# q and k computed by column, with the pair swap of the rotation done by DMA

## The edit

q and k now come out of TensorE with channels on partitions: the weights are the stationary operand, the transposed x-hat (512 tokens) moves, and ScalarE adds the bias in the eviction. Two DMAs for each of q and k write a copy with neighbouring partitions exchanged, and the rotation is three operations of 128 x 512 for each of q and k, on the same engines as before (GpSimd, VectorE in batch 0). The cosine and sine tables are widened on GpSimd and transposed once at the start. v alone is computed by token. The stages lie at other steps, small loads of the tables move from SyncE's queue to ScalarE's, and WARM loses eight matmuls.

```diff
-    ("xT2", 0, -54), ("qkv", 0, -53), ("qkv", 1, -53), ("qkv", 2, -51), ("qkv", 3, -49),
-    ("rope", 0, -47), ("rope", 1, -46), ("rope", 2, -45), ("rope", 3, -43),
-    ("kT", 0, -40), ("kSplit", 0, -40), ("qT", 0, -38), ("qSplit", 0, -38),
+    ("xT2", 0, -54), ("kT", 0, -53), ("swapK", 0, -52), ("qT", 0, -51), ("swapQ", 0, -50), ("v", 0, -49),
+    ("ropeK", 0, -50), ("ropeK", 1, -49), ("ropeK", 2, -48), ("kSplit", 0, -47),
+    ("ropeQ", 0, -46), ("ropeQ", 1, -45), ("ropeQ", 2, -44), ("qSplit", 0, -43),
...
-WARM = {("gate1", 0, 0): 2, ("xT2", 0, 0): 6, ("kT", 0, 0): 5, ("xT3", B - 1, 0): 6, ("gate2", B - 1, 0): 2}
+WARM = {("gate1", 0, 0): 2, ("xT2", 0, 0): 3, ("xT3", B - 1, 0): 6, ("gate2", B - 1, 0): 2}
...
             what, b, x = st
-            qk = qkv[b % 2][:, :, 0:2 * C]
...
+            k = what[-1].lower()
             if x == 0:
                 if b == 0:
-                    eng.wait_ge(tables_in, 16 * 4)
-                    eng.wait_ge(dequantized, 2)
-                wait_read(eng, ("qkv", b, 3))
-                ns.tensor_tensor(qk, qk, b_qkv[:, 0:2 * C].unsqueeze(1).broadcast_to([P, T, 2 * C]),
-                                 ALU.add).then_inc(rope_part, 1)
+                    eng.wait_ge(tables_ready, 2)
+                wait_read(eng, (f"{k}T", b, 0))
+
+                wait(eng, split_ready[k], b)
+                ns.tensor_tensor(whole[k][:], plain[k][:], cosT[:], ALU.mult).then_inc(rope_part[k], 1)
             elif x == 1:
...
+                eng.wait_ge(plain_swapped[k], 32 * (b + 1))
+                ns.tensor_tensor(swapped[k][:], swapped[k][:], sinT[:], ALU.mult).then_inc(rope_part[k], 1)
             else:
-                eng.wait_ge(rope_part, 4 * b + 4)
-                ns.tensor_tensor(rot_a[:], rot_a[:], rot_b[:], ALU.add).then_inc(rot_ready, 1)
+                eng.wait_ge(rope_part[k], 3 * b + 2)
+                ns.tensor_tensor(whole[k][:], whole[k][:], swapped[k][:], ALU.add).then_inc(rope_part[k], 1)
...
+                elif what in ("swapK", "swapQ"):
+                    k = what[-1].lower()
+                    wait_read(sp, (f"{k}T", b, 0))
+
+                    wait(sp, rope_part[k], 3 * b)
+                    for e in range(2):
+                        sp.dma_start(swapped[k][e:P:2, :], plain[k][1 - e:P:2, :]).then_inc(plain_swapped[k], 16)
...
+                elif what in ("kT", "qT"):
+                    k = what[0]
+                    wait_dense(act, st)
+                    if b == 0:
+                        act.wait_ge(dequantized, 2)
+
+                    wait(act, rope_part[k], 3 * b)
+                    wait(act, plain_swapped[k], 32 * b)
+                    nc.scalar.activation(plain[k][:], dense_ps[bank(st)][:], ACT.Identity,
+                                         bias=b_col[:, "qk".index(k):"qk".index(k) + 1]).then_inc(dense_read[bank(st)], 1)
...
-                elif what == "qkv":
+                elif what == "v":
                     wait_dense(act, st)
...
-                    nc.scalar.copy(qkv[b % 2][:, x, :], dense_ps[bank(st)][:, 0:3 * C]).then_inc(dense_read[bank(st)], 1)
+
+                    wait(act, v_ready, b - 1)
+                    nc.scalar.copy(flat(v_rows[b % 2]), dense_ps[bank(st)][:]).then_inc(dense_read[bank(st)], 1)
...
+                if st == ("xT2", 0, 0):
+
+                    pe.wait_ge(tables_wide, 2)
+                    for src, dst in zip(wide, (pv_ps, max_ps[2])):
+                        for t in range(T):
+                            ins = nc.tensor.transpose(dst[:, tile(t)], src[:, tile(t)], ident[:])
+                        ins.then_inc(tables_T, 1)
...
                 elif what in ("kT", "qT"):
-                    pe.wait_ge(rot_ready, b + 1)
+                    if what == "kT":
+                        wait_read(pe, ("xT2", b, 0))
                     at = 0 if what == "qT" else C
-                    transposes(st, lambda t: rot_a[:, t, at:at + C])
+                    nc.tensor.matmul(dense_ps[k][:], w_qkvT[:, at:at + C], xT_2[:],
+                                     start=True, stop=True).then_inc(dense_ready, 1)
...
-                elif what == "qkv":
-                    if x == 0:
-                        wait_read(pe, ("xT2", b, 0))
-                    nc.tensor.matmul(dense_ps[k][:, 0:3 * C], xT_2[:, tile(x)], w_qkvT[:],
-                                     start=True, stop=True).then_inc(dense_ready, 1)
+                elif what == "v":
+                    for t in range(T):
+                        ins = nc.tensor.matmul(dense_ps[k][:, tile(t)], xT_2[:, tile(t)], w_qkvT[:, 2 * C:3 * C],
+                                               start=True, stop=True)
+                    ins.then_inc(dense_ready, 1)
```

More of the change, by code:

```diff
@@ L65 @@
 ] + [("pv", 4 * g + t, 8 * g + 2 * t + 2) for g in range(GROUPS) for t in range(T)]
-SECOND = {"xT2": 9, "qkv": 9, "rope": 9, "kT": 9, "kSplit": 9, "qT": 9, "qSplit": 9, "vAug": 9, "place": 5}
-ON_DVE = {("norm1", 0), ("split1", 0), ("norm2", 0), ("rope", 0), ("kSplit", 0), ("qSplit", 0),
+SECOND = {"xT2": 9, "kT": 9, "swapK": 9, "qT": 9, "swapQ": 9, "v": 9, "ropeK": 9, "kSplit": 9, "ropeQ": 9, "qSplit": 9,
+          "vAug": 9, "place": 5}
+ON_DVE = {("norm1", 0), ("split1", 0), ("norm2", 0), ("ropeK", 0), ("kSplit", 0), ("ropeQ", 0), ("qSplit", 0),
           ("norm3", B - 1), ("split3", B - 1)}
@@ L98 @@
 PLAN = plan()
-WARM = {("gate1", 0, 0): 2, ("xT2", 0, 0): 6, ("kT", 0, 0): 5, ("xT3", B - 1, 0): 6, ("gate2", B - 1, 0): 2}
-DENSE_USERS = ("maxT", "oT", "xT1", "xT2", "xT3", "kT", "qT", "attnT", "proj", "down1", "down2", "qkv",
+WARM = {("gate1", 0, 0): 2, ("xT2", 0, 0): 3, ("xT3", B - 1, 0): 6, ("gate2", B - 1, 0): 2}
+DENSE_USERS = ("maxT", "oT", "xT1", "xT2", "xT3", "kT", "qT", "attnT", "proj", "down1", "down2", "v",
                "gate1", "gate2", "up1", "up2")
@@ L148, in macaron_layer @@
         rows_qkv = probs[:, 3, 0, :]
+        wide = [probs[:, 0, k, :] for k in range(2)]
+        cosT = sb("cosT", [P, L])
+        sinT = sb("sinT", [P, L])
         w_hi = {k: sb(f"w_{k}_hi", [P, HID], F32R) for k in ("gate", "up")}
@@ L153, in macaron_layer @@
         w_projT = sb("w_projT", [P, C])
-        b_qkv = sb("b_qkv", [P, 3 * C])
+        b_v = sb("b_v", [P, C])
+        b_col = sb("b_col", [P, 2])
         b_proj = sb("b_proj", [P, C])
@@ L175, in macaron_layer @@
         hid = sb("hid", [P, J, L])
-        qkv = [sb(f"qkv{k}", [P, T, 3 * C]) for k in range(2)]
-        rot_a = sb("rot_a", [P, T, 2 * C])
-        rot_b = sb("rot_b", [P, T, 2 * C])
+        plain = {k: sb(f"{k}_plain", [P, L]) for k in "kq"}
+        swapped = {k: sb(f"{k}_swapped", [P, L]) for k in "kq"}
+        v_rows = [sb(f"v_rows{k}", [P, T, C]) for k in range(2)]
         operand = {k: [sb(f"{k}_op{n}", [P, GROUPS, L], F32R) for n in range(2)] for k in "qk"}
@@ L219, in macaron_layer @@
         res_ready = sem("res_ready")
-        rope_part = sem("rope_part")
-        rot_ready = sem("rot_ready")
+        tables_wide = sem("tables_wide")
+        tables_T = sem("tables_T")
+        tables_ready = sem("tables_ready")
+        plain_swapped = {k: sem(f"plain_swapped_{k}") for k in "kq"}
+        rope_part = {k: sem(f"rope_part_{k}") for k in "kq"}
         placed = [sem(f"placed{g}") for g in range(GROUPS)]
@@ L304, in split @@
             k = what[-1] if what in ("split1", "split3") else what[0]
-            wait_read(eng, (f"xT{k}" if k in "13" else f"{k}T", b, 0))
-            if k in "kq":
+            if k in "13":
+                wait_read(eng, (f"xT{k}", b, 0))
+            else:
+                eng.wait_ge(rope_part[k], 3 * (b + 1))
                 for g in range(GROUPS):
@@ L316, in rope @@
             what, b, x = st
-            qk = qkv[b % 2][:, :, 0:2 * C]
-            src = qk.rearrange("p t (h d) -> p t h d", d=D)
-            ra = rot_a[:].rearrange("p t (h d) -> p t h d", d=D)
-            rb = rot_b[:].rearrange("p t (h d) -> p t h d", d=D)
+            k = what[-1].lower()
             if x == 0:
                 if b == 0:
-                    eng.wait_ge(tables_in, 16 * 4)
-                    eng.wait_ge(dequantized, 2)
-                wait_read(eng, ("qkv", b, 3))
-                ns.tensor_tensor(qk, qk, b_qkv[:, 0:2 * C].unsqueeze(1).broadcast_to([P, T, 2 * C]),
-                                 ALU.add).then_inc(rope_part, 1)
-            elif x == 1:
[L329 to L340, removed]
-            else:
-                eng.wait_ge(rope_part, 4 * b + 4)
-                ns.tensor_tensor(rot_a[:], rot_a[:], rot_b[:], ALU.add).then_inc(rot_ready, 1)
+                    eng.wait_ge(tables_ready, 2)
+                wait_read(eng, (f"{k}T", b, 0))
+                wait(eng, split_ready[k], b)
+                ns.tensor_tensor(whole[k][:], plain[k][:], cosT[:], ALU.mult).then_inc(rope_part[k], 1)
+            elif x == 1:
+                eng.wait_ge(plain_swapped[k], 32 * (b + 1))
```

(49 more changed lines are left out.)

## The computation

```python
def apply_rotary(x, cos, sin):
    x1 = x[..., ::2]
    x2 = x[..., 1::2]
    x_rot = jnp.stack((-x2, x1), axis=-1).reshape(x.shape)
    return x * cos + x_rot * sin

def _L0_attn_ref(x, qkv_w, qkv_b, proj_w, proj_b):
    qkv = x @ qkv_w.T + qkv_b
    qkv = qkv.reshape(B, L, 3, H, D).transpose(2, 0, 3, 1, 4)
    q, k, v = (qkv[0], qkv[1], qkv[2])
    q = apply_rotary(q, cos, sin)
    k = apply_rotary(k, cos, sin)
    attn = softmax(einsum('bhqd,bhkd->bhqk', q, k) * scale)
    out = einsum('bhqk,bhkd->bhqd', attn, v)
    return out.transpose(0, 2, 1, 3).reshape(B, L, C) @ proj_w.T + proj_b

x = x + 0.5 * ffn(layernorm(x))      # silu(x wg.T) * (x wu.T), then wd
x = x + attn(layernorm(x))
x = x + 0.5 * ffn(layernorm(x))
```

## Baseline

| what | value |
|---|---|
| median of 3 runs | 1112.93 us (1111.11 to 1115.59) |
| the profiled execution: its own time | 1114.19 us |
| the profiled execution: its span | 1112.3 us |
| TensorE busy | 1029.6 us, 93% |
| VectorE busy | 896.0 us, 81% |
| ScalarE busy | 712.4 us, 64% |
| GpSimd busy | 527.2 us, 47% |
| mean granted TensorE clock | 0.969 |

### Profiler output for the unedited kernel

One profiled execution on the slowest core, in us unless ns is written; L12 is line 12 of the kernel. 1 busy time (PEld: TensorE's weight loads), 2 busy tenths in 40 slices (PEclk: granted clock), 3 DMA queues, 4 the chain that ended last, 5 costly groups with the idle time before them and its releaser, 6 DMA issues. The chain is left out here.

```text
span 1112.3 us, 18629 instructions
## 1 busy us (share of the span) xinstructions
PE 1029.6 (93%) x6415; PEld 491.3 (44%) x6415; DVE 896.0 (81%) x1869; ACT 712.4 (64%) x1351; POOL 527.2 (47%) x574
## 2 busy tenths in 40 slices
PE   7778989999999999999999999999999999989887
PEld 5334334444445444444444444444444444334334
DVE  4567879888888889898888889888888888888523
ACT  2102767667676767677676767677676767676761
POOL 6444455637282745647381845547282815320200
PEclk9866999999999999999999999999999999999998
DMA  2110202020211102020211102020201011020000
GB/s 65 34 45 1 58 19 59 18 56 17 56 27 41 42 19 59 15 55 18 56 27 49 34 25 58 12 55 27 56 18 52 21 31 42 18 56 11 3 10 9
DMA packets 27325, 38.14 MB, mean 34 GB/s; under 512 B 8096, under 2 KB 9760, under 8 KB 27232
## 3 DMA queue, kind: packets, MB, share of 16 engines
q1 hardware_dynamic: 26656, 36.17, 12.6%
q10 hardware_dynamic: 576, 0.79, 0.3%
HBM read 5.34 MB, written 4.19 MB: 9 GB/s over the span
## 5 line engine op out<-in xcount | busy, mean ns | idle before, releaser
L566 DVE TENSOR_REDUCE neg_max<-max_ps 128x1 f32<-128x512 f32 x1024 | 668.0, 682 | 131.4 <-PE max_ps L721 128.4
L495 ACT ACTIVATE probs<-exp_ps 128x512 f32<-128x512 f32 x1000 | 543.6, 597 | 185.4 <-PE exp_ps L709 183.1
L721 PE MATMUL max_ps<-k_op,q_op 32*128 32x512 f32 x1024 | 326.4, 505 | 9.6 <-DVE neg_max L566 8.7
L709 PE MATMUL exp_ps<-q_op,k_op 32*128 32x512 f32 x1000 | 310.3, 496 | 15.4 <-ACT probs L495 15.3
L737 PE MATMUL pv_ps<-probs,v_aug 128*32 128x512 f32 x2048 | 272.9, 605 | 3.5 <-ACT probs L495 3.5
L709 PEld LDWEIGHTS exp_ps<-q_op,k_op 32*128 32x128 f32 x1000 | 123.8, 182 | 247.2 <-ACT probs L495 177.6
L442 POOL TENSOR_SCALAR var_eps<-mean_var 128x4 f32<-128x4 f32 x48 | 11.7, 243 | 284.1 <-DVE mean_var L630 284.1
L721 PEld LDWEIGHTS max_ps<-k_op,q_op 32*128 32x128 f32 x1024 | 129.8, 184 | 29.2 <-DVE neg_max L566 24.2
L767 PE MATMUL dense_ps<-w_downT,hid 128*128 128x128 f32 x768 | 102.5, 285 | 6.1 <-DVE hid L609 4.5
L767 PEld LDWEIGHTS dense_ps<-w_downT,hid 128*128 128x128 f32 x768 | 91.6, 194 | 21.5 <-issue 15.8
L534 ACT ACTIVATE tanh<-dense_ps 128x512 f32<-128x512 f32 x96 | 57.7, 601 | 62.7 <-PE dense_ps L760 60.9
(11 more groups left out here) (123 smaller groups left out, 1157.8 us busy)
## 6 DMA issues: line engine op xcount, KB each, us to landing
q_op<-q_hi SPq DMA_DIRECT2D x128, 64.0 KB
k_op<-k_hi SPq DMA_DIRECT2D x120, 64.0 KB
x_in<-L_attn_x SPq DMA_DIRECT2D x16, 256.0 KB, 2.7
q_op<-q_lo SPq DMA_DIRECT2D x64, 64.0 KB
out<-y_out SPq DMA_DIRECT2D x16, 256.0 KB, 2.0
k_op<-k_lo SPq DMA_DIRECT2D x60, 64.0 KB
q_op<-zeros SPq DMA_DIRECT2D x64, 16.0 KB
q_op<-max_rows SPq DMA_DIRECT2D x64, 16.0 KB
```

The lines of the kernel that those rows point to most:

```text
L495: nc.scalar.activation(probs[:, t, hs, :], exp_bank(n)[:], ACT.Exp).then_inc(exp_done, 1)
L566: nc.vector.tensor_reduce(neg_max[x // PAIR_TILES][:, t, 4 * half + hs:4 * half + hs + 1], max_ps[m % N_MAX][:], AX_X, ALU.max, negate=Tru ...
L709: nc.tensor.matmul(exp_bank(n)[:], operand["k"][b % 2][head_strip(hs), g, tile(t)], operand["q"][b % 2][head_strip(hs), g, :], start=True, ...
L721: nc.tensor.matmul(max_ps[m % N_MAX][:], operand["q"][b % 2][head_strip(hs), g, tile(t)], operand["k"][b % 2][head_strip(hs), g, :], start ...
```

## Measured

Run time went down by 0.79%.

The changed kernel took 1104.03 us, the median of 4 runs (1102.76 to 1105.23), against 1112.16 us in the same set (4 runs, 1111.11 to 1115.59). The ratio is 0.9921, with a 95% interval of 0.9896 to 0.9946: faster by 8 us. Forecast were 1097 us, 16 us faster.

The account below looks back on a forecast made before the run. TensorE was taken as the limit: some 1.1 us a batch, 16 to 17 us over 15 batches, counted as 14 us, plus 2 to 3 us in the opening, gave 1097 us, 8 times in 10 between 1086 and 1109.

Parts of the forecast that it names:

- TensorE sets the pace: Steady stretch: TensorE, busy 577.36 of 600 us, is the limit, so its time taken out of a batch comes off the end.
- The transpositions' price: Two groups of four transpositions of k and q hold TensorE's order 0.58 us each, 1.16 us a batch.
- the projection would be nearly neutral: Computing q, k and v on TensorE hardly changes: 2.92 us a batch before, about 3.0 us after.
- the share of that sum that comes back: Of 16 to 17 us over 15 batches, 80 to 85% is gained, 14 us; VectorE fills part of the freed time.
- The opening: First batch's chain loses bias add and eight transpositions, gains a DMA swap and the tables: 2 to 3 us in favour.
- The swaps by DMA: With the rope on GpSimd they start earlier in the batch and have many steps to land before operands are placed.
- The way to the other side: Fewer warming matmuls keep the clock low some 30 us longer, costing 15 us and more: about 1119 us; slower by over 0.5%: 0.06.

## Looking back

### Why the time fell, and by half of the forecast

The kernel got faster by 8 us (1112.16 to 1104.03 us), and the gain that the runs show is that two groups of four transpositions a batch left TensorE's order. In the steady stretch only half of their time came back: the period of a batch fell from 62.21 to 61.63 us (the mean of 12), by 0.59 us, while the two groups had held TensorE's order for 0.58 us each. With dummy transpositions put back at the old steps of batches 2 to 15, and everything else as changed, the period was 62.22 us again and the time 1114.87 us, 1.0017 of the kernel before (interval 0.9997 to 1.0037).

The other half met a wait that the transpositions had covered. The scores for the exponentials have two banks. Before, ScalarE's second eviction had freed its bank while TensorE was still transposing, and both score tiles started together. With the transpositions gone, the second tile starts 0.31 us behind the first, 0.06 us after that eviction ends. With one small copy more on ScalarE ahead of that eviction, the changed kernel's period rose from 61.62 to 61.86 us and the second score tile moved with the eviction; the kernel before with the same copy stayed at 62.25 us. The Trainium skill asks for guarding these banks by semaphore ("PSUM — Partial Sum Buffer", section "PSUM bank collisions raise a hardware error"): TensorE's write and ScalarE's read may not meet in one bank. The trace agrees as far as it goes, the tile starting 0.06 us after the eviction's end; what a collision does, no run here shows.

Point by point:

- "TensorE sets the pace": right on average, and too coarse. It was busy 577.36 us of 600 before and 577.96 after, although 1.16 us a batch had been taken out of its order; a share that doesn't move when work leaves can't say that the work's time comes off the end. The Trainium skill ("Perfetto Trace Analysis", section "Identifying the Most-Contended Engine") says that TensorE's matmul busy share is no good measure of how close it is to its limit. The trace agrees, by these two numbers.
- The transpositions' price, 0.58 us a group, and that the projection would be nearly neutral (2.92 us before, about 3.0 after): right in direction and close in size, 3.04 us before by the same count and 3.07 after.
- The step that failed is the share of that sum that comes back, put at 80 to 85% and, as the reason for the rest, at VectorE. It was half (0.59 of 1.16 us), and the engine was ScalarE, busy 426.04 of 600 us, which the forecast had called not the limit. In the 12 steady periods that is 7.1 us. The next period gave 0.7 us and one stretch of batch 2 another 1.2 us (from its output transpositions to the next gate, 8.45 us before, 7.22 after): 9.1 us that can be read off for batches 2 to 15, where 14 us were forecast for 15 batches.
- The opening, put at 2 to 3 us in favour: not shown. The profiled executions reached the first output projection 6.1 us earlier (172.79 against 178.85 us), but three others with the changed opening reached it at 177.84 us (dummy transpositions in the last batch alone), 177.56 us (dummy transpositions in batches 2 to 15) and 176.39 us (the copy on ScalarE), and one of the kernel before, with the copy on ScalarE, at 177.62 us. The clock differs with them: from 88 to 112 us it averaged 0.78 of full in the quickest of those with the changed opening and 0.57 in the slowest.
- The swaps by DMA: right. GpSimd waited 0.4 us for them in 600 us.
- The way to the other side, that fewer warming matmuls would leave the clock low some 30 us longer: it did not happen in the profiled execution, but others come part of the way. Over the first 120 us the granted clock averaged 0.77 both before and after, but 0.70 to 0.72 in the three other executions with the changed opening, against 0.77 in the kernel before with the copy on ScalarE. That is an estimate of 12 to 17 us more at half the clock.

Three of these windows of the opening: the kernel before, the changed kernel, and the changed kernel with dummy transpositions for the last batch alone (the clock is the third number from the right).

```profile
0.00:120.00 120.00, 91.01 (x343) 52.95 (x343) 74.82 (x161) 25.49 (x48) 57.99 (x72) 0.77 0.14 36
0.00:120.00 120.00, 86.81 (x349) 50.73 (x349) 74.56 (x168) 27.63 (x50) 59.19 (x80) 0.77 0.17 49
0.00:120.00 120.00, 86.98 (x323) 51.83 (x323) 70.28 (x161) 24.46 (x44) 54.56 (x75) 0.70 0.17 48
```

One loss in the profile looked like the change's doing and is not shown to be. The granted clock stood at 0.50, TensorE's lower level of 1.2 GHz, from about 979 to 993 us, and the period there took 61.24 us where the kernel before took 56.41. TensorE had been busy 8.0 and 8.7 us of each 10 us from 950 to 970. But the execution with the extra copy on ScalarE, whose order on TensorE is the changed kernel's, had been busy 9.7 and 7.8 us there and ran through the same place at 1.00, in 56.50 us. With dummy transpositions put back, for the last batch alone or for batches 2 to 15, there was still a short fall. Whether the lighter order makes such falls more frequent stays open. The Trainium skill ("TensorE: Matmul & The Clock Gate", section "What's actually happening") has the clock set to one of these two levels by how busy TensorE has been recently, and the number of slow matmuls at a kernel's start varying from run to run. The trace agrees on the levels, 0.50 and 1.00, and on an opening that varies.

Taken over all runs, the clock leaned against the change. Its mean was 0.963 to 0.967 in the four runs of the changed kernel and 0.966 to 0.977 in 21 of the kernel before. From these and the spans, an estimate in the median is 80 us at the lower level against 62 us. Among the 21 runs of the kernel before, the time rises by 0.28 us with each us at the lower level, so by estimate some 5 us of what the change gave went there. No run separates the fewer warming matmuls, the late fall and the rest of the new opening as its cause.

So in the profiled execution (10.5 us of gain in the span) two pieces that vary with the clock from one execution to the next nearly cancel: 4.9 us of the opening (6.1 less the 1.2 of batch 2's stretch, which lies in it) and the 4.8 us lost late. That the median's 8 us lies near the 9.1 us of the steady work is in part luck: if the lower clock took some 5 us, some 4 us were gained elsewhere, most likely in the opening, which no run shows by itself.

### What to carry to other kernels

Work taken out of the order of the engine that sets the pace is worth what is left after the next releaser in that very step: read when the other engines' releases come there, and count only up to the latest of them. An engine that is busy 70% of the time can hold a step as well as one that is busy 87%, if what it frees is one of two buffers. And a busy share that stands near 100% before and after a cut says nothing about the cut; the distance between two markers of the steady stretch does, to a few hundredths of a us here, where whole times scattered by several us.

### What the runs showed of the hardware that was not expected

- A ScalarE copy of 128 x 32 took 0.21 us in the records, but between two evictions of 128 x 512 it delayed the second by only about 0.11 us: it starts 0.10 us before the eviction ahead of it ends, and the next eviction starts 0.11 us before the copy's end.
- One kernel order on TensorE came to the same point of the program at 172.79, 176.39 and 177.84 us in three executions, with low clock for different lengths in the opening, while the 12 steady periods of a batch, at full clock, agreed to a few hundredths of a us in the two of them without the copy on ScalarE.
